# The gate's shift by the maximum and its last product on GpSimd, with the exponentials in step 54 and their sum in step 56

### Which function is being tuned?

```python
x = x + attention(layernorm(x), ...)
h = layernorm(x)                                     # (8, 1024, 256)
logits = jnp.einsum('bsd,ed->bse', h, gate_w)         # 16 logits for each row
scores = jax.nn.softmax(logits, axis=-1).transpose(0, 2, 1)
topk_w, topk_idx = jax.lax.top_k(scores, cap)         # 128 rows for each expert
```

### What does the change do?

Before, VectorE takes the maximum of the gate's logits and subtracts it (step 52), ScalarE takes the exponentials (step 53), and VectorE sums them, takes the reciprocal and multiplies (step 55). The change leaves maximum, sum and reciprocal on VectorE, and gives the subtraction (step 52) and the product (step 57) to GpSimd; ScalarE's exponentials move to step 54, and the sum to step 56. New semaphores carry the hand-overs. The same is done after the loop for the last sequence.

```diff
+            def shift_logits(b):                       # GpSimd
+                pool.wait_ge(top_ready, b + 1)
+                if b:
+                    pool.wait_ge(scored, b)
+                nc.gpsimd.tensor_tensor(shifted[:], LG[:], top[:].unsqueeze(2).to_broadcast([P, TT, E]),
+                                        ALU.subtract).then_inc(shifted_ready, 1)
+            def scores(b):
+                pool.wait_ge(total_ready, b + 1)
+                nc.gpsimd.tensor_tensor(SC[:, :, b * E:b * E + E], powers[:],
+                                        total[:].unsqueeze(2).to_broadcast([P, TT, E]), ALU.mult).then_inc(scored, 1)
...
+                if b and S == 52:
+                    shift_logits(b - 1)
+                if b and S == 57:
+                    scores(b - 1)
...
+            shift_logits(B - 1)
+            scores(B - 1)
...
-            def shift_logits(b):                       # VectorE
+            def top_logits(b):
                 dve.wait_ge(rot_done, done(("lg", b, 3)))
-                own.inc(nc.vector.reduce_max(top[:], LG[:], AX.X))
-                own.wait(dve)
-                nc.vector.tensor_tensor(shifted[:], LG[:], top[:].unsqueeze(2).to_broadcast([P, TT, E]),
-                                        ALU.subtract).then_inc(shifted_ready, 1)
-            def finish_gates(b):
+                if b:
+                    dve.wait_ge(shifted_ready, b)
+                nc.vector.reduce_max(top[:], LG[:], AX.X).then_inc(top_ready, 1)
+            def total_powers(b):
                 dve.wait_ge(powers_ready, b + 1)
+                if b:
+                    dve.wait_ge(scored, b)
                 own.inc(nc.vector.reduce_sum(total[:], powers[:], AX.X))
                 own.wait(dve)
-                own.inc(nc.vector.reciprocal(total[:], total[:]))
-                own.wait(dve)
-                own.inc(nc.vector.tensor_tensor(SC[:, :, b * E:b * E + E], powers[:],
-                                                total[:].unsqueeze(2).to_broadcast([P, TT, E]), ALU.mult))
+                nc.vector.reciprocal(total[:], total[:]).then_inc(total_ready, 1)
...
                 if prev and S == 52:
-                    shift_logits(b - 1)
-                if prev and S == 55:
-                    finish_gates(b - 1)
+                    top_logits(b - 1)
+                if prev and S == 56:
+                    total_powers(b - 1)
...
-            shift_logits(B - 1)
-            finish_gates(B - 1)
+            top_logits(B - 1)
+            total_powers(B - 1)
...
-                if V >= STEPS and V % STEPS == 53:
+                if V >= STEPS and V % STEPS == 54:
                     gate_powers(V // STEPS - 1)
```

More of the change, by code:

```diff
@@ L244, in attention @@
         powers_ready = sem("powers_ready")
+        top_ready = sem("top_ready")
+        scored = sem("scored")
+        total_ready = sem("total_ready")
         dve_own = sem("dve_own")
```

### What did one profiled run look like?

How to read it: one execution, slowest core, us unless ns; L and a number is a source line. 1 busy time by engine, 2 the same in 40 slices (tenths; PEclk the granted TensorE clock), 3 DMA queues, 4 the chain that set the end, 5 groups by cost and what they waited for, 6 DMA issues and landing times. The chain is left out here.

```text
span 2352.2 us, 42150 instructions
## 1 busy us (share of the span) xinstructions
PE 2186.0 (93%) x15502; PEld 1270.0 (54%) x15502; DVE 1848.3 (79%) x3103; ACT 1557.9 (66%) x3056; POOL 1051.3 (45%) x1561
## 2 busy tenths in 40 slices
PE   4899999999999999999999997899979999999996
PEld 3233333334333333343333224788868888888986
DVE  4899999999999999999999993566654555555553
ACT  2489999999998998998998895333323334334332
POOL 4442555564465456456451220000004666666664
PEclk8699999999999999999999998899999999999998
DMA  4002013112122122122122012432313444544543
GB/s 114 5 26 35 17 41 71 35 45 67 35 67 65 33 61 53 35 61 51 35 59 46 24 44 74 135 107 81 106 61 101 105 101 107 109 96 109 112 91 36
DMA packets 204835, 156.19 MB, mean 66 GB/s; under 512 B 110080, under 2 KB 185728, under 8 KB 204672
## 3 DMA queue, kind: packets, MB, share of 16 engines
q1 hardware_dynamic: 180096, 120.47, 18.3%
q0 software_dynamic: 24576, 33.57, 8.3%
HBM read 78.50 MB, written 50.33 MB: 55 GB/s over the span
## 5 line engine op out<-in xcount | busy, mean ns | idle before, releaser
L604 DVE TENSOR_REDUCE sb_MX<-ring 128x1 f32<-128x512 f32 x2048 | 1281.7, 683 | 65.6 <-PE ring L874 41.9
L718 ACT ACTIVATE sb_PR<-rot 128x512 f32<-128x512 f32 x2048 | 1118.3, 610 | 124.0 <-PE rot L885 108.7
L874 PE MATMUL ring<-sb_KT,sb_QT 32*128 32x512 bf16 x2048 | 503.7, 391 | 76.4 <-DVE sb_MX L604 63.0
L896 PE MATMUL pv<-sb_PR,sb_VA 128*32 128x512 f32 x4096 | 548.0, 607 | 2.6 <-ACT sb_OT L770 0.6
L874 PEld LDWEIGHTS ring<-sb_KT,sb_QT 32*128 32x128 bf16 x2048 | 122.0, 91 | 674.1 <-DVE sb_MX L604 620.6
L885 PE MATMUL rot<-sb_QT,sb_KT 32*128 32x512 bf16 x2048 | 405.7, 386 | 0.9
L1194 ACT ACTIVATE ex_GL<-ex_gu 128x512 f32<-128x512 f32 x128 | 76.5, 598 | 348.6 <-PE ex_gu L63 346.4
L1261 DVE TENSOR_TENSOR ex_HF<-ex_GL,ex_gu 128x512 f32<-128x512 f32 x128 | 87.5, 683 | 252.1 <-ACT ex_GL L1194 252.1
L1109 POOL TENSOR_TENSOR ex_pool_scratch<-identity 128x1 f32<-128x1 f32 x96 | 35.4, 369 | 461.4 <-POOLq L951 316.6
L1152 POOL DMA_INDIRECT out<-ex_YS,ex_rows_out x128 | 209.9, 1640 | 43.6 <-issue 43.1
L61 PE MATMUL ex_gu<-ex_XH,weights_high 128*128 128x512 f32 x512 | 201.0, 393 | 2.4 <-DVE ex_XL L1253 2.4
(11 more groups left out here) (170 smaller groups left out, 4108.3 us busy)
## 6 DMA issues: line engine op xcount, KB each, us to landing
sb_XA<-x SPq DMA_DIRECT2D x8, 1024.0 KB, 5.4
sb_XR<-x SPq DMA_DIRECT2D x8, 1024.0 KB, 5.3
out<-sb_XR SPq DMA_DIRECT2D x8, 1024.0 KB, 4.5
xn<-sb_XN SPq DMA_DIRECT2D x8, 1024.0 KB, 4.6
xn2T<-sb_XT SPq DMA_DIRECT2D x8, 1024.0 KB, 4.2
sh_XG<-xn2T SPq DMA_DIRECT2D x16, 512.0 KB, 5.4
sh_X<-out SPq DMA_DIRECT2D x16, 512.0 KB, 4.8
weights<-WgT SPq DMA_DIRECT2D x16, 512.0 KB, 4.2
```

Of the source, the lines that this page charges most:

```text
L604: nc.vector.reduce_max(MX[:, unit % 2, half, j, qt % 4:qt % 4 + 1], ring[m % RING][:], AX.X).then_inc(ring_done, 1)
L718: out = nc.scalar.activation(PR[V % P_STEPS][:, j, :], R[:], ACT.Exp, scale=0.25)
L874: nc.tensor.matmul(ring[m % RING][:], QT[g][r, P * qt:P * qt + P], KT[g][r, 512 * half:512 * half + 512], start=True, stop=True, tile_posi ...
L896: out = nc.tensor.matmul(pv_bank[head(j), :], VA[b % 2][:, kt, 4 * g + j, :], PR[V % P_STEPS][:, j, :], start=(kt == 0), stop=(kt == TT - 1))
```

### How fast was the old version?

| | us |
|---|---|
| median of 3 runs | 2351.36 |
| lowest and highest | 2350.05, 2356.03 |
| profiled execution, its own time | 2354.57 |
| its span | 2352.2 |
| TensorE busy | 2186.0 (93%) |
| VectorE busy | 1848.3 (79%) |
| ScalarE busy | 1557.9 (66%) |
| GpSimd busy | 1051.3 (45%) |

### Did it help?

The edit hardly moved the run time (-0.17%).

| | before | after |
|---|---|---|
| median of 20 runs, us | 2351.31 | 2348.03 |
| lowest and highest, us | 2348.4, 2356.6 | 2344.98, 2351.96 |
| ratio, 95% interval | | 0.9983 (0.9975 to 0.9991) |
| span of the profiled execution, us | 2352.2 | 2349.5 |

The account below looks back on a forecast made before the run. The prediction took VectorE to bound the loop, busy for 126.72 of 130 us. Six gates' gain and the last gate's cost, -4.5 + 0.4 = -4.1 us, gave 2347.3 us, between 2342.5 and 2351.5.

Parts of the forecast that it names:

- Six gates count: Of eight gates seven lie in the loop; the seventh falls where no maxima are left, so six gain: 6 x 0.75 = 4.5 us.
- The size of the gain, 0.75 us a gate: In the loop, subtraction and product leaving VectorE, with the hand-over to itself, save 0.7 to 0.8 us for each sequence.
- I expect no wait: At GpSimd's product in the loop: the split of the maxima starts 0.2 us later, but the unit needing it doesn't wait.
- The last gate: Eighth gate, after the loop: operations of 0.29 us against 0.4 on GpSimd, plus two hand-overs, cost 0.4 us.
- The rival, a slower kernel by a GpSimd that falls behind: In the loop, late shift and maxima lose 1.5 us in six sequences: 2356 us; chance of over 0.3% slower 0.05.

### Why was the prediction right?

The forecast was 2347.3 us, 4.1 less than before; the medians moved by 3.3, to 2348.03, and the direction and the main cause hold. Two terms of the sum missed in opposite ways, the gain at the gates by 0.7 us and a loss put at nothing by 1.5, so a part of the closeness is luck.

**Main cause.** The kernel got 3.3 us faster because the loop runs at VectorE's pace, and the change takes a subtraction and a product per sequence off VectorE. The trace shows it between two joins, the operations that put the two halves of the row maxima together once in eight steps: with a gate between them they lay 22.00 us apart before and 21.10 after. Each part alone gave its share: with the product alone on GpSimd 0.58 us at each of the first five gates and 0.34 at the sixth, and with the subtraction alone 0.29 at the sixth, the one gate where nothing else disturbed it. At that gate the whole change gained 0.66, close to 0.34 + 0.29.

**Six gates count.** The prediction said that the seventh gate falls in steps where VectorE has no maxima left. It does: the last join is over by then, and VectorE waits 5.82 us for the exponentials in the kernel after and 3.54 before.

**The size of the gain, 0.75 us a gate, was too low for five gates.** The first five gained 0.90, the sixth 0.66: 5 x 0.90 + 0.66 = 5.2 us against the 4.5 predicted. The estimate took the time from one operation's start to the next reduction, 0.21 and 0.46, and added little for the wait of each operation on the one before. From the sum's reciprocal to the next reduction it was 0.70 us before and is 0.12 after. That difference of 0.58 has a part which isn't the product's own work: the product took 0.54 us on VectorE beside GpSimd's long operations, and 0.29 alone.

**"I expect no wait" is the step that failed.** The prediction looked at GpSimd's fullest stretch, saw 0.27 us of idle time ahead of the split of the maxima, took the split to start 0.2 us later (0.4 - 0.27 would be 0.13), and asked only whether the next unit on TensorE would be late. But the split waits for VectorE's join, and just ahead of it GpSimd has a squaring of 1.89 us, which ended only 0.04 us before the join began. The prediction's own gain moves that join 0.75 us nearer, and it asked nothing about that. In the run the join came 0.90 us nearer; the squaring came only 0.06, because GpSimd starts this stretch 0.32 us earlier but has the product in front of the squaring, which takes up 0.26 of that. So the squaring still ran for 0.80 us when the join began; the join took 0.83 us in place of 0.18, and 0.30 us were given back at each of five gates, 1.5 us in all. Moving the squaring one step later, behind the split, brought the join back to 0.18 us and the give-back to nothing. A join of 0.74 us beside the same squaring stood already in the trace of the kernel before, at 244.64 us. The Trainium skill, on the page "SBUF — State Buffer", section "SBUF: two separate sides", says that a VectorE operation with two SBUF inputs and a GpSimd operation that reads SBUF hold one port pair in turn, and that the loser blocks until the winner is done. By that rule the join can't end before the squaring, and the trace agrees: 583.65 against 583.62 us. Why it ends only 0.03 us behind, though alone it takes 0.17, no run here shows.

**The last gate.** Predicted at 0.4 us more, as GpSimd is slower and two hand-overs come in; it took 2.47 us in place of 2.13, so 0.34 more.

**The sum with measured terms:** -5.2 + 1.5 + 0.34 = -3.4 us, against 3.3 in the medians and 3.9 in the means, which is as close as the scatter allows. The span of the profiled execution fell by 2.7 only: TensorE's clock rose earlier at the start, which gained 1.10 us, and fell once in the last projections, which cost 1.52, both in places that the change doesn't touch; the rest are differences of 0.03 us or less.

**The rival, a slower kernel by a GpSimd that falls behind,** didn't come: ScalarE waited for GpSimd's subtraction only once in the whole execution, for 0.83 us after the loop, and the granted clock stayed at 1.00 at all six gates. What the prediction didn't ask is whether the change of steps matters. Moving the steps alone, with all operations still on VectorE, cost 0.43 us at each of the first five gates and at three of them 1.4 to 2.4 more (2359.81 us in its one run, 2350.62 before): the product then took 0.92 us beside a GpSimd operation that had just begun, TensorE waited 0.88 us, and at those three its clock fell. Here the later steps are harmless because the product leaves VectorE with them; the same steps with only the subtraction moved lost time at five gates of six.

### What carries over to other kernels?

In this loop, where VectorE was busy for 97% of a stretch, work that left it was gained in full at the gate, and a part was lost again at the next meeting with GpSimd. But an operation with two SBUF inputs is worth the time that it takes in its place, not the time that it takes alone: here 0.54 or 0.92 us beside long GpSimd operations and 0.29 without. When work goes to GpSimd, look not only for idle time there but for which VectorE operation will now start under a long GpSimd one, counting also how far the gain itself moves VectorE. Where they meet, the long one can go to the other side of a hand-over that both engines wait for anyway, as it did here. For effects of a few tenths of a microsecond per turn, compare the starts of one recurring instruction in two traces; the medians of runs that spread, as here, over 7 to 8 us can't resolve them.

### What did the runs show of the hardware?

Two VectorE operations with two SBUF inputs each, begun here under a long GpSimd operation, ended close behind it: the join (128x16) by 0.03 us, the product (128x128) by 0.14 to 0.15. So the join took 0.83 us in place of 0.17, and the product 0.92 in place of 0.29. VectorE's reductions of PSUM show no such stretch beside the same GpSimd operations: 12 of them took 7.54 us, 0.63 each, and near the end of the loop, with GpSimd idle, 11 took 7.29 us, 0.66 each.

A short stall can cost more than its length. Where TensorE had waited 0.88 us and was busy 1.01 of 2 us, its granted clock, 1.00 until then, was 0.56 on the mean of the next 2 us, most of them at the lower level of 1.2 GHz in place of 2.4, and the gate lost 1.4 to 2.4 us more than a gate without a fall. A stall of 0.87 to 0.89 us came at five gates with the steps moved alone and at five with the subtraction moved alone, and at no gate of the other kernels, where no fall shows either; the clock fell at three and at four of them. At one of the others TensorE had been busy 0.85 of 2 us and the clock stayed at 1.00, so what decides isn't shown.

The clock also moved without any change near it. At the start it reached full speed by 92 to 96 us in one profiled execution and only behind 96 us in the five others:

```profile
92.00:96.00 4.00, 3.58 (x30) 1.39 (x33) 3.95 (x8) 3.60 (x8) 0.00 (x0) 0.98 0.00 0
```

That is the kernel with one squaring of GpSimd moved one step later; in the kernel before it was:

```profile
92.00:96.00 4.00, 3.65 (x21) 0.42 (x16) 2.48 (x4) 2.17 (x4) 0.00 (x0) 0.50 0.00 0
```

The former was 3.2 us ahead of the latter by 119 us, 2.9 of it gained between 72 and 119 us, where the change has no work. At the end of the loop, from the last join to the last logits, the six profiled executions took 51.74 to 56.38 us, with a mean granted clock of 0.84 in the fastest (its last 24 us) and 0.68 in the slowest (its last 29). Much of the scatter between runs may come from these two places; that it does wasn't tested.
